# One-hot experts rebuilt in row and column tiles, ties and bias added by products, router weights turned by TensorE

## The diff under test

In the L0 experts: the ties are added by a product of 128 rows that starts the logits' bank, and VectorE reads the logits from there. The tokens are gathered by 16 products of 32 rows and 128 columns, one in each of four row tiles of TensorE, where there were four of 128 rows and 512 columns; the right side that VectorE builds is a quarter as wide. All four copies of their result wait for the last of them. The bias is put into the banks of the up products by two products of 128 rows, and ScalarE and VectorE each take the relu of one half straight from the bank. The copies of the down products write 16 neighbours at a time. The last 16 products swap their sides: the one-hot table is the weight, in four column tiles, and the result, now by token, is copied and turned by TensorE before it goes into X by halves. In L3 the diagonal is picked by four small turns, one half of the weight row is made by ScalarE, one comparison marks equal weights, and GpSimd removes those that are not earlier; the counting of ties moves to the third round. The constants and a bias table that are loaded early are larger: the tie table goes from 16 to 128 columns of 128 rows, and bias_rows (128x128) is new. The diff, without most unchanged lines:

```diff
-        "tie": np.broadcast_to(np.linspace(0.0, 1e-6, NE, dtype=np.float32)[None], (128, NE)),
+        "tie": np.pad(np.broadcast_to(np.linspace(0.0, 1e-6, NE, dtype=np.float32)[:, None], (NE, 128)), ((0, 128 - NE), (0, 0))),
...
-        "group8": (p // NE == np.arange(8)[None]),
+        "pair16": (p // NE % 2 == np.arange(2)[None]),
...
-    "ln x_in": 12, "first 0": 4, "a0 0": 8,  "a0 2": 8, "ln1.2 mean 0": 16, "ln1.2 square 0": 2, "f0 0": 9, "f0 3 0": 8, "f0 4": 7,
+    "ln x_in": 12, "first 0": 4, "a0 0": 8,  "a0 2": 8, "ln1.2 mean 0": 16, "ln1.2 square 0": 2, "f0 0": 9, "f0 2": 2, "f0 4": 4, "f0 10": 3, "f0 11": 2,
...
-        bd = tiles[:, 6:10]
+        bd = w[6].rearrange("p (t m) -> p t m", t=NT)
...
-        biased = [w[4 + half][:].rearrange("p (q g) -> p q g", g=NG) for half in range(2)]
...
+        LOGITS, TURNED, SEL, UP0, DOWN, TURN, BY_TOKEN, F0_OUT = 2, 6, (0, 1, 4, 5), (2, 6), (0, 1, 2, 5), (3, 4, 6, 1), (2, 0), (5, 1)
+        def of_tile(r):
+            return sel.rearrange("p s (r a) -> p r s a", r=4)[:, r]
         def f0_pe(pe):
+            def bias(half):
+                nc.tensor.matmul(ps[UP0[half]], bias_rows[:], ident[:, 16 * half:16 * half + 16].rearrange("p (q o) -> p q o", o=1).broadcast_to([128, 16, NG]),
+                                 start=True, stop=False, skip_group_check=True)
+            nc.tensor.matmul(ps[LOGITS], k("tie"), ident[:, 0:NE].rearrange("p (o t) -> p o t", o=1).broadcast_to([128, NG, NE]), start=True, stop=False, skip_group_check=True)
...
-            nc.tensor.matmul(ps[0][:], ctl[:], h, start=True, stop=True).then_inc(sem("f0_logit"), 1)
+            nc.tensor.matmul(ps[LOGITS], ctl[:], h, start=False, stop=True, skip_group_check=True).then_inc(sem("f0_logit"), 1)
...
-                i = nc.tensor.transpose(ps[2][:, 128 * t:128 * t + 128], permT[:, 128 * t:128 * t + 128], ident)
+                i = nc.tensor.transpose(ps[TURNED][:, 128 * t:128 * t + 128], permT[:, 128 * t:128 * t + 128], ident)
...
+            bias(0)
...
-                warm(f"f0 3 {t}")
-                pe.wait_ge(sem("f0_bd"), at("f0_bd", t + 1))
-                nc.tensor.matmul(ps[SEL[t]][:], htok[:, 128 * t:128 * t + 128], bd[:, t, :], start=True, stop=True).then_inc(sem("f0_sel"), 1)
+                if t % 2 == 0:
+                    pe.wait_ge(sem("f0_bd"), at("f0_bd", t // 2 + 1))
+                for r in range(4):
+                    rows = slice(32 * r, 32 * r + 32)
+                    i = nc.tensor.matmul(ps[SEL[r]][:, 128 * t:128 * t + 128], htok[rows, 128 * t:128 * t + 128], bd[rows, t, :], start=True, stop=True,
+                                         skip_group_check=True, tile_position=(32 * r, 0))
+            i.then_inc(sem("f0_sel"), 1)
+            bias(1)
...
-                        i = nc.tensor.matmul(ps[1 + half][64 * e:64 * e + 64, 32 * (q % 16):32 * (q % 16) + 32],
-                                             f1[:, 2 * q + e, :], sel[:, 2 * q + e, :], start=True, stop=True,
+                        i = nc.tensor.matmul(ps[UP0[half]][64 * e:64 * e + 64, 32 * (q % 16):32 * (q % 16) + 32],
+                                             f1[:, 2 * q + e, :], sel[:, 2 * q + e, :], start=False, stop=True,
...
-                    warm("f0 5")
...
-                    pe.wait_ge(sem("f0_act"), at("f0_act", 1))
-                elif n == 1:
-                    warm("f0 6")
-                    pe.wait_ge(sem("f0_up_b"), at("f0_up_b", 1))
-                elif n == 2:
-                    warm("f0 7")
-                    pe.wait_ge(sem("f0_act"), at("f0_act", 2))
-                    pe.wait_ge(sem("f0_up_b"), at("f0_up_b", 2))
+                if n % 2 == 0:
+                    warm(f"f0 {5 + n}")
+                    pe.wait_ge(sem("f0_reluA"), at("f0_reluA", n // 2 + 1))
+                    pe.wait_ge(sem("f0_reluD"), at("f0_reluD", n // 2 + 1))
...
-            for n in range(4):
-                for m in range(4):
-                    i = nc.tensor.transpose(ps[TURN[n]][:, 128 * m:128 * m + 128],
-                                            inter[:, 2 * (4 * n + m):2 * (4 * n + m) + 2, :].rearrange("p g s -> p (g s)"), ident)
+            for t in range(NT):
+                for r in range(4):
+                    i = nc.tensor.transpose(ps[TURN[t]][:, 128 * r:128 * r + 128],
+                                            inter[:, 8 * r + 2 * t:8 * r + 2 * t + 2, :].rearrange("p g s -> p (g s)"), ident)
...
-            for n in range(NG // 2):
-                if n % 4 == 0:
-                    warm("f0 9")
-                    name = ("f0_trevA", "f0_trevD")[n // 4 % 2]
-                    pe.wait_ge(sem(name), at(name, n // 8 + 1))
-                i = nc.tensor.matmul(ps[2][:, 32 * n:32 * n + 32], inter_tok[:, n, :], permBD[:, 32 * n:32 * n + 32],
-                                     start=True, stop=True)
-            i.then_inc(sem("f0_out"), 1)
+            for t in range(NT):
+                name = ("f0_trevA", "f0_trevD")[t % 2]
+                pe.wait_ge(sem(name), at(name, t // 2 + 1))
+                for r in range(4):
+                    n = 4 * t + r
+                    i = nc.tensor.matmul(ps[BY_TOKEN[t // 2]][32 * r:32 * r + 32, 128 * (t % 2):128 * (t % 2) + 128], permBD[:, 32 * n:32 * n + 32], inter_tok[:, n, :],
+                                         start=True, stop=True, skip_group_check=True, tile_position=(0, 32 * r))
+                if t % 2 == 1:
+                    i.then_inc(sem("f0_tok"), 1)
+            for v, name in enumerate(("f0_tokA", "f0_tokD")):
+                warm(f"f0 {10 + v}")
+                pe.wait_ge(sem(name), at(name))
+                for t in range(2):
+                    i = nc.tensor.transpose(ps[F0_OUT[v]][:, 128 * t:128 * t + 128], out_tok[v][:, 128 * t:128 * t + 128], ident)
+                i.then_inc(sem("f0_out"), 1)
         def f0_act(act):
...
-            for t in (0, 2):
-                act.wait_ge(sem("f0_sel"), at("f0_sel", t + 1))
-                nc.scalar.activation(sel[:, :, 8 * t:8 * t + 8], ps[SEL[t]][:].rearrange("p (g s) -> p s g", g=8), ACT.Copy).then_inc(sem("f0_selA"), 1)
+            act.wait_ge(sem("f0_sel"), at("f0_sel"))
+            for r in (0, 2):
+                nc.scalar.activation(of_tile(r), ps[SEL[r]].rearrange("p (t g s) -> p s (t g)", t=NT, g=2), ACT.Copy).then_inc(sem("f0_selA"), 1)
+            act.wait_ge(sem("inner_zeros"), 1)
...
-                act.wait_ge(sem("f0_up_b"), at("f0_up_b", half + 1))
-                act.wait_ge(sem("inner_zeros"), 1)
-                for e in range(2):
-                    r = slice(64 * e, 64 * e + 64)
-                    i = nc.scalar.activation(inner[r, 16 * half:16 * half + 16, NG * e:NG * e + NG], biased[half][r], ACT.Relu)
-                i.then_inc(sem("f0_act"), 1)
+                act.wait_ge(sem("f0_up"), at("f0_up", half + 1))
+                nc.scalar.activation(inner[0:64, 16 * half:16 * half + 16, 0:NG], ps[UP0[half]][0:64, :].rearrange("p (q g) -> p q g", q=16), ACT.Relu).then_inc(sem("f0_reluA"), 1)
...
-                nc.scalar.activation(inter.rearrange("p g s -> p s g")[:, 16 * n:16 * n + 16, :],
-                                     ps[DOWN[n]][:].rearrange("p (s g) -> p s g", s=16), ACT.Copy).then_inc(sem("f0_devA"), 1)
+                nc.scalar.activation(inter[:, :, 16 * n:16 * n + 16], ps[DOWN[n]].rearrange("p (s g) -> p g s", s=16), ACT.Copy).then_inc(sem("f0_devA"), 1)
...
+            act.wait_ge(sem("f0_tok"), at("f0_tok", 1))
+            nc.scalar.activation(out_tok[0][:, 0:256], ps[BY_TOKEN[0]][:, 0:256], ACT.Copy).then_inc(sem("f0_tokA"), 1)
         def f0_dve(dve):
...
-            nc.vector.tensor_tensor(lg[:].rearrange("p (g t) -> p g t", t=NE), ps[0][:].rearrange("p (g t) -> p g t", t=NE),
-                                    k("tie").rearrange("p (o t) -> p o t", o=1).broadcast_to([128, NG, NE]), ALU.add).then_inc(sem("vector1"), 1)
+            nc.vector.tensor_reduce(gmax, ps[LOGITS].rearrange("p (g t) -> p g t", t=NE), AX.X, ALU.max).then_inc(sem("vector1"), 1)
...
-            nc.vector.tensor_reduce(gmax, lg[:].rearrange("p (g t) -> p g t", t=NE), AX.X, ALU.max).then_inc(sem("vector1"), 1)
-            dve.wait_ge(sem("vector1"), step("vector1"))
-            nc.vector.tensor_tensor(permT[:].rearrange("p (g t) -> p g t", t=NE), lg[:].rearrange("p (g t) -> p g t", t=NE),
+            nc.vector.tensor_tensor(permT[:].rearrange("p (g t) -> p g t", t=NE), ps[LOGITS].rearrange("p (g t) -> p g t", t=NE),
...
-            for t in range(NT):
-                i = nc.vector.tensor_tensor(bd[:, t, :].rearrange("p (g s) -> p g s", g=8),
-                                            ps[2][:, 128 * t:128 * t + 64].rearrange("p (o s) -> p o s", o=1).broadcast_to([128, 8, 64]),
-                                            k("group8").rearrange("p (g o) -> p g o", o=1).broadcast_to([128, 8, 64]), ALU.mult)
-                i.then_inc(sem("f0_bd"), 1)
```

(91 more changed lines are left out.)

## What the kernel has to compute

```python
def _L0_ffn_ref(x, controller, f1, f2, bias):       # 16 tokens per group, 16*4 = 64 experts of 64
    grouped = x.reshape(x.shape[:-2] + (-1, ne, d))
    logits = jnp.einsum('...btd,des->...btes', grouped, controller)
    tie = jnp.linspace(0.0, 1e-06, ne, dtype=logits.dtype).reshape(ne, 1, 1)
    logits = logits + tie
    perm = (logits == jnp.max(logits, axis=-3, keepdims=True)).astype(x.dtype)
    sel = jnp.einsum('...btd,...btes->...besd', grouped, perm)
    inner = jax.nn.relu(jnp.einsum('...besd,desf->...besf', sel, f1) + bias)
    inter = jnp.einsum('...besf,esfd->...besd', inner, f2)
    out = jnp.einsum('...besd,...btes->...btd', inter, perm)
    return out.reshape(x.shape)

# L3 ffn, the choice of tokens
    weights = (x @ router_w)[..., 0] + router_b[0]
    topv, topi = jax.lax.top_k(weights, k)          # equal weights: the earlier token ranks first
```

## Where the time went without the edit

| | |
|---|---|
| time, median of 3 | 321.03 us |
| profiled execution, its own time | 322.42 us |
| its span, slowest core (all cores) | 320.6 us (316.3 to 320.6) |
| granted TensorE clock, core of the trace | 0.987 (9 in each 8 us slice but one, which has 6) |
| PE, DVE, ACT, POOL busy | 295.2, 190.6, 144.4, 39.6 us |
| the chain of waits, by engine | PE 65%, DVE 19%, ACT 6%, issue 4%, DMA 3% |
| L0 experts, first product to first sum into X | 30.19 to 54.62 us |
| L3, first router product to the last count | 286.23 to 292.46 us |
| first transfers on the chain of waits | wide<-in_wmod, 4.09 to 14.27 us |

### Profiler output for the unedited kernel

How to read it: one execution, slowest core, us unless ns; L and a number is a source line. 1 busy time by engine, 2 the same in 40 slices (tenths; PEclk the granted TensorE clock), 3 DMA queues, 4 the chain that set the end, 5 groups by cost and what they waited for, 6 DMA issues and landing times.

```text
span 320.6 us, 5865 instructions; the slowest of 8 cores (316.3 to 320.6 us)
## 1 busy us (share of the span) xinstructions
PE 295.2 (92%) x2330; PEld 168.9 (53%) x2330; DVE 190.6 (59%) x517; ACT 144.4 (45%) x250; POOL 39.6 (12%) x101
## 2 busy tenths in 40 slices
PE   7799999999899998899889999999999888999995
PEld 5577598547765454433333563444653322487663
DVE  0726744576656658866763346765257995356654
ACT  4213151538343556466787434322374597431131
POOL 8200001400000003533343100000001000000000
PEclk9969999999999999999999999999999999999999
DMA  7999008600009005540000030000026300000000
GB/s 160 311 341 277 4 4 214 224 41 4 4 18 301 4 2 158 122 116 0 1 2 1 2 131 0 2 0 0 0 77 155 99 0 0 2 2 0 3 0 33
DMA packets 14509, 22.55 MB, mean 70 GB/s; under 512 B 3815, under 2 KB 12105, under 8 KB 13770
## 3 DMA queue, kind: packets, MB, share of 16 engines
q1 hardware_dynamic: 14192, 22.04, 23.7%
q10 hardware_dynamic: 290, 0.14, 0.2%
HBM read 18.77 MB, written 4.46 MB: 72 GB/s over the span
## 4 chain that ended last, share of the span: by engine, by line
PE 65%; DVE 19%; ACT 6%; issue 4%; DMA 3%; SPq 1%; POOL 1%; DVEq 0%; ACTq 0%; POOLq 0%
PE banks L401 9%; PE banks L1452 5%; PE banks L1412 4%; DVE small L1630 4%; DMA wide<-in_wmod 3%; PE banks L421 3%; PE banks L1716 2%; PE banks L1717 2%; PE banks L1462 2%; PE banks L425 2%; DVE banks L1627 2%; PE banks L1434 2%; PE banks L598 1%; PE banks L1128 1%; PE banks L572 1%
## 5 line engine op out<-in xcount | busy, mean ns | idle before, releaser
L401 PE MATMUL banks<-zerosb_wide,zerosb 128*128 128x256 bf16 x423 | 59.2, 280 | 1.7 <-POOL zerosb_wide L2498 1.3
L401 PEld LDWEIGHTS banks<-zerosb_wide,zerosb 128*128 128x128 bf16 x423 | 40.4, 101 | 15.8 <-issue 6.0
L1627 DVE CUSTOM_DVE_ANT_0 banks<-banks,const 128x128 f32<-128x128 f32 (+3 forms) x64 | 30.4, 514 | 12.2 <-PE banks L1412 11.6
L1533 ACT ACTIVATE wide<-banks 128x1024 f32<-128x1024 f32 (+3 forms) x44 | 34.3, 791 | 6.4 <-PE banks L1434 5.5
L1412 PE MATMUL banks<-tiles 128*128 128x512 bf16 (+4 forms) x96 | 27.8, 330 | 6.6 <-DVE small L1627 3.6
L1452 PE MATMUL banks<-wide 128*64 128x512 f32 (+3 forms) x128 | 23.6, 455 | 0.0
L1412 PEld LDWEIGHTS banks<-tiles 64*128 64x128 bf16 (+1 forms) x96 | 8.2, 94 | 29.0 <-DVE small L1627 12.2
L1434 PE MATMUL banks<-tiles 128*128 128x512 bf16 (+4 forms) x96 | 22.0, 329 | 0.9 <-ACT tiles L1533 0.4
L1630 DVE TENSOR_REDUCE small<-banks 128x1 f32<-128x512 f32 x32 | 20.0, 684 | 2.8 <-PE banks L1412 2.7
L435 ACT ACTIVATE sq<-banks 128x256 f32<-128x256 f32 x18 | 6.9, 384 | 30.5 <-PE banks L421 30.1
L1590 POOL TENSOR_SCALAR_AFFINE_SELECT wide<-wide 128x256 f32<-128x256 f32 x32 | 12.6, 407 | 20.6 <-ACT wide L1533 20.0
(11 more groups left out here) (498 smaller groups left out, 550.3 us busy)
## 6 DMA issues: line engine op xcount, KB each, us to landing
tiles<-image SPq DMA_DIRECT2D x20, 128.0 KB, 3.1
f<-in_L_ffn_f SPq DMA_DIRECT2D x1, 2048.0 KB, 16.1
f<-in_f_down SPq DMA_DIRECT2D x1, 2048.0 KB, 21.1
turned<-in_f_turned SPq DMA_DIRECT2D x1, 1728.0 KB, 9.2
wide<-in_wmod SPq DMA_DIRECT2D x1, 1152.0 KB, 10.1
f<-in_stack_const SPq DMA_DIRECT2D x1, 1152.0 KB, 10.4
wide<-in_mask SPq DMA_DIRECT2D x1, 1024.0 KB, 5.8
image<-tiles SPq DMA_DIRECT2D x4, 192.0 KB, 3.0
```

The lines of the kernel that those rows point to most:

```text
L401: nc.tensor.matmul(ps[place["bank"]][:, 0:256], zerosb[:], zerosb_wide[:], start=True, stop=True)
L1533: nc.scalar.activation(exp_tile(width, t)[:, :, o:T], banks[:, t_banks(t), o:T], ACT.Exp).then_inc(sem("att_exp"), 1)
L1627: nc.vector.tensor_tensor_reduce(ps[S_BANK[half]][:, 0:L], ps[S_BANK[half]][:, 0:L], k("causal")[:, T - L:T], 1.0, -3.0e38, ALU.add, ALU.m ...
```

## Timing with the edit

Faster: a run takes 1.1% less time than it did.

The changed kernel takes 0.9886 times the time before, 95% interval 0.9845 to 0.9927: from 321.02 us to 317.4 us by the ratio, 1.1% faster. The median of all its six runs is 317.97 us (316.81 to 332.31). Two of them, 331.74 and 332.31 us, had two cores at a granted clock of 0.92 and are not in the ratio; the other four have a median of 317.24 us. The profiled execution took 317.29 us, with a span of 314.8 us on its slowest core (all cores 312.5 to 314.8; before 316.3 to 320.6).

A forecast was written before the change was run, and what follows sets the result against it. The L0 experts were taken as one serial chain on the path that sets the end. Experts 4.6, L3 0.3, constants 0.2 lost: 321.0 - 4.6 - 0.3 + 0.2 = 316.3 us, stated as 316.5, range 315.0 to 318.6.

The forecast's parts named there:

- the term of the ties: L0 experts: the table of ties frees one VectorE pass of 0.70 us, counted as 0.6 us gained.
- bias and relu: L0 experts: the bias pass leaves and half the relu is ready before the up products end, 0.4 us gained.
- Gather: L0 experts: products from 3.68 to 1.2 us, copies' wait costs 0.7 more; up products start 2.2 us earlier, ties included.
- Return: L0 experts, products back to tokens: 3.49 us falls to about 1 with 32-column weights, copy and two turns added; net 1.7.
- the copy of the down products: L0 experts: the last strided copy falls from 1.03 to about 0.69 us, 0.35 us gained.
- L3: VectorE reaches its comparisons about 1 us earlier, but 20 products of zeros start later and hold TensorE; 0.3 us remains.
- Larger constants: At the start: 54 KB more ahead of the transfer that opens the chain, 0.2 us lost.
- The other side: Up and down products: clock falls to half, adding up to 7.9 us, ending at 324.4; slower by over 0.2%: chance 0.03.

The follow-up runs named there:

- the small selection: Changed kernel with GpSimd's selection of earlier ties in L3 cut to one column in 128, so ties are not told apart; 319.06 us in one run.
- the moved zeros: Changed kernel with 8 zero products moved from before the logits to behind the down products, 10 fewer in L3, GpSimd's selection cut to one column in 128; 317.06 us.

## Afterwards

### Why the prediction was right, and where a step of it was not

The main cause is as forecast: two groups of small products in the L0 experts became short. The gather of tokens, 3.70 us before and 1.17 after, overlaps in row tiles of TensorE; the return to tokens, 3.49 and 1.21 us, uses weights of 32 columns in column tiles. With the gather alone put back to four products of 128 rows the kernel took 318.92 us and the stretch from h (the layer norm's result, from which these experts start) to their first sum into X 2.15 us more; with the return alone put back it took 318.22 us and that stretch 1.63 us more. Both lie on the chain of waits that sets the end, and the stretch went from 24.57 to 20.20 us. It is this stretch that proves them, as it is the same on nearly every core to 0.02 us; the whole times with one part put back, 0.9934 and 0.9918 times the time before, have intervals (0.9913 to 0.9955, 0.9895 to 0.9941) that overlap that of the changed kernel (0.9886, 0.9845 to 0.9927). The forecast of 316.5 us and the 317.4 us that the ratio gives lie 0.9 us apart, inside the interval of the measurement. That they lie so near is in part luck: the term of the ties gave 0.4 us less than forecast and that of bias and relu 0.2 us more, and outside the changed code one stretch grew by 0.54 us and another shrank by 0.38 us, neither of them foreseen.

- **Gather.** Forecast: 3.68 to 1.2 us, and 0.7 lost since all four copies wait for the last product; builds of half the width and a bias product beside them were to change little. Measured: 1.17 us, 0.62 lost between the gather and the up products, and 0.24 lost ahead of the gather. The 0.62 is not shown to be the copies': they end 0.14 us before the up products start, as they did before (0.15), but the second bias product and four products of zeros (1.05 + 0.44 us) end just there too, and no run took them away with the gather as changed. The 0.24 comes since VectorE's build starts 1.18 us after the turns of the one-hot table do, for 0.77 before; why is open. The forecast took the 1.2 us from 32 passes in four row tiles in the second layer, and doubted it since it read those as 32 columns wide. That was a misreading: they move 128 columns, the very shape of the new gather. Kernel before, core 4:

```profile
72.69 1.17 PE L736 MATMUL banks<-const,wide 32*128 32x128 f32 x32
```

  With the same products ordered so that one tile worked four times in a row the gather took 2.79 us, which shows that neighbours in different tiles overlap. (Each row tile writes its own bank, so that order also puts neighbours into one bank; for row tiles no run tells tile from bank.) The Trainium skill, page "TensorE: Matmul & The Clock Gate", section "Part 3: Packing small matmuls — row/col tiling", says that products in different row groups run at the same time; this trace agrees. Its own case, with 512 columns and four tiles, gained a factor of 3.07; the factor between the two orders here, with 128 columns, is 2.79/1.17 = 2.4.
- **Return.** Forecast: 1.7 us net. Measured: 1.64. Its 32 passes took 3.49 us with 128-column weights and 1.21 us on the chain, 38 ns each, with 32-column ones in column tiles. The forecast gave the narrower weights as the reason. The tiles have a part in it: a pass of 128 32-bit columns alone would take about 115 ns, an estimate from the gather before (3.68 us for 8 passes of 512 columns), so the new passes must overlap. No run has narrow weights without the tiles.
- **Bias and relu; the copy of the down products.** Forecast: 0.4 and 0.35 us. Measured: 0.59 from the up to the down products, and 0.33. The copy went from 1.03 to 0.69 us when it wrote 16 neighbours in a row and not every 64th element; neither of these two terms was tested by itself.
- **Ties: the term that was mis-sized.** Forecast: 0.6 us from the VectorE pass that falls away, and nothing for the product of ties that takes its place. Measured from h to the turns of the one-hot table: 3.54 to 3.38 us, about 0.17. The product needs nothing of h, but TensorE takes its list in order: the product of ties (0.97 us) pushed the nine products of zeros behind it back (0.98 us), so that these were still running when h was ready, and the logits started 0.77 us after h, where they had started 0.15 us after it. With eight of the nine zeros left out it was 0.15 us again, and 2.82 us passed from h to the turns, 0.72 less than before, so the pass itself was worth what it takes; the stretch to the first sum fell by 0.55 us to 19.65. That kernel, which also left out ten zeros in L3, took 315.14 us.
- **L3: right size, wrong reason.** Forecast: VectorE reaches its comparisons of the weights 1 us earlier, of which the 20 products of zeros on TensorE leave 0.3. Measured: it reaches them 0.77 us earlier, and the whole (weight row to ranks) went from 5.48 to 5.16 us. The zeros alone were not the limit: with ten fewer it was 5.07 us. GpSimd's new selection stretched a comparison on VectorE from 0.28 to 0.66 us, and taking that away alone left 5.16. With both taken away it was 4.70, the full 0.77 less than before. Two waits ended within 0.1 us of each other, and I had named one.
- **Larger constants.** Forecast: 0.2 us lost at the start. The large transfer behind them (1152 KB) landed 10.4 us after its issue for 10.1, but the time to the first h spreads over 4 us among cores, so its medians (27.38 and 27.55 us) do not settle this term.
- **Not foreseen.** +0.54 us between the first sum and L3, and -0.38 us after the ranks, in code that the change does not touch. Most of the first is a stall of TensorE in the second layer, 0.72 to 1.31 us idle ahead of one product, which was not there before. Part of it is hidden, as TensorE waited for others a little later anyway: that part of the second layer (from the first product of line 813 of the kernel after to the first of line 839) took 5.15 to 5.74 us on the 8 cores, 5.46 in the median, where the same part took 4.99 before. The second is 28.04 us before, 27.66 after, and 28.05 again with the gather put back, so it does not come from L3's change; its cause stays open.
- **The other side.** A fall of the clock in the up and down products, by fewer zeros and more gaps, did not come in the kernel as changed: the granted clock of the slowest core is at 9 tenths or more in every slice from 24 us on. Nor did it come with eight zeros fewer (mean clock 0.995 to 1.000). With the gather's products in the other order the clock fell on two of eight cores, to 0.75 to 0.76 between 34 and 41 us on one of them, and the stretch took 23.7 us there for 22.13. So such a fall can come in this place; that fewer zeros or gaps bring it is not shown.

### What to carry to other kernels

Small products with few rows or few output columns pay when neighbours in the list lie in different tiles: the order of the loop was worth 1.6 us here, of the 2.5 that the gather's products lost. Work that needs no input is free only if the engine that does it is idle until the input comes; count what stands ahead of it in that engine's list, fillers included. When a step gains less than its own chain says, look for two waits that end together: taking one away shows nothing, and only both together tell.

### What was not expected of the hardware

TensorE's stall in the second layer hangs on how many of its products stand ahead, not on what they do. In the changed kernel, core 2:

```profile
80.07 0.70 PE L818 MATMUL banks<-tiles,wo_b 128*128 128x256 f32 x2
81.62 0.67 PE L822 MATMUL banks<-tiles,wo_b 128*128 128x256 f32 x2 [0.85 <-issue]
```

It was there on all cores in the changed kernel and in the three variants that keep the number of its products up to that place (the other order of the gather, the small selection, the moved zeros), 0.41 to 1.56 us. It was at this product on no core before or with the gather put back, the return put back, or eight zeros fewer. In the last two of these it came later in the list, where again 1108 weight loads stand ahead: the pause between weight loads there was 0.46 to 0.74 us on three cores with eight zeros fewer, and 0.37 to 0.47 us on three with the return put back. On some cores the trace names an instruction of VectorE (L938) or ScalarE (L892) as the releaser, but the product does not wait for it in the program; on the others it names none. Code is brought in packets all through the kernel; after, from 74 to 84 us:

```profile
DMA packets 3, 0.05 MB, mean 5 GB/s; under 512 B 0, under 2 KB 0, under 8 KB 0
## 3 DMA queue, kind: packets, MB, share of 16 engines
q8 instruction: 3, 0.05, 1.9%
```

The times of these packets, 16384 bytes each, tie the stall to them: on all 32 cores of the four kernels that have it, the weight load after the pause starts 1.29 to 1.65 us behind the end of such a packet, while that load's own time varies from 78.66 to 83.64 us. With eight zeros fewer the load at the same count keeps this distance on all 8 cores, 1.31 to 1.52 us. That it is a wait for code is thus well supported, though no trace shows the wait itself or why the code came late here, and that queue 8 is TensorE's is read from this tie alone. The Trainium skill, page "Runtime: NRT & Kernel Launch", section "Instruction fetch mechanics", says that each engine's instructions come in blocks of 16 KiB ahead of their use; the packets' size agrees. The same section says that fetching is hidden behind the issue of instructions; if this stall is such a fetch, the measured idle time decides against that here.

GpSimd's 0.82 us selection made VectorE's `tensor_scalar`, 0.28 us by itself, 0.38 us longer, although they share no data. The Trainium skill, page "SBUF — State Buffer", section "Who interferes with whom", says that the two engines share a pair of ports, which such an instruction of VectorE can want whole, and that the later one then waits for the other to end; the comparison's return to 0.28 us with a small selection agrees.
